# First eight tiles of edge weights read as one broadcast row in place of 128 stored rows, in a graph network kernel on eight cores

## The chip, the cores and the metric

The kernel runs on one Trainium2 chip, on all 8 cores, each of which handles its own share of the batch. The metric is the device time of one launch in microseconds, taken from the slowest core. Cores 0 to 3 are one die, 4 to 7 the other.

## The reference

For every graph of a batch of 64 (128 nodes, 64 features), the reference runs a two-layer network on every pair of nodes (128 x 128 edges), weights each edge's result by the adjacency value, sums over one node of the pair, and runs three small node layers and a layer norm on the result:

```python
e_in = jnp.concatenate([innode, outnode], axis=-1)
node2edge = jax.nn.relu(e_in @ W_e1 + b_e1)
edge2edge = jax.nn.relu(node2edge @ W_e2 + b_e2)
out = jnp.einsum('bij,bijh->bjh', adj, edge2edge)
out = jax.nn.relu(out @ W_n1 + b_n1)
out = jax.nn.relu(out @ W_n2 + b_n2)
out = jnp.concatenate([x, out], axis=-1) @ W_out + b_out
x = _layernorm(x + out, axis=-1)
```

Everything is float32. Each core has 8 graphs.

## The kernel before

**Tiles and pairs.** The 128 hidden channels lie on the 128 partitions. A tile is 8 target nodes j by 128 source nodes i, so a graph has 16 tiles and a core 128 tiles. Two tiles are a pair (64 on a core); the first edge layer, the transfers of edge weights and the ring `y_ring` go by pairs, the rest by tiles.

**What one pair costs each engine.** The first edge layer is separable: each core computes v and u per node once (L496, L497, later L508), and GpSimd adds them for all edges of a pair with one instruction (L272, 128x2048). ScalarE applies the relu to the pair in place (L311). TensorE multiplies each half tile with `W_e2` into PSUM (L533), ring `z_ps` of three tiles. VectorE (L445) takes max(z, -b) times the edge weights of `adj_wide` and sums them over i with the instruction's accumulator; three couples of nodes of a tile go through one 128x256 instruction each, the other two nodes through one 128x128 instruction each. For the couples ScalarE sums the first node of each again (L321), and the second is found by difference on GpSimd (L256, L283). The first four tiles' first layer is made in small pieces by VectorE (L413) and ScalarE (L293), so that TensorE can start while GpSimd begins at pair 2. After every two graphs the node layers and the norm are slipped in between.

**The edge weights.** VectorE needs an edge weight on all 128 partitions, as every hidden channel uses the same one. `adj_wide` is a ring in SBUF of `A_RING` = 12 chunks, each of two tiles (8 KB on each partition, 1 MB in all). SyncE issues all transfers on one queue, in the order in which its program writes them:

- `adj_chunk(c)` (L213 to L219) reads chunk c from `adj_t` in HBM: the source is one row of 2048 numbers, and `partition_broadcast` names it 128 times, once for each partition. From chunk 12 on it first waits for the ring slot to be freed (`z_free`).
- `first_tile(t)` (L209 to L211), for tiles 0 to 7 alone, reads from a tensor of its own, `adj_first`, in which the host has stored each tile's row 128 times (L635, L636), so that every partition's 4 KB is read from an address of its own. Each tile is its own transfer of 512 KB with its own semaphore `tile_in[t]`.

The order on SyncE (L227 to L248) is: the first weights, the edge layer's weights, tiles 0 to 4, `x_sb` (260 KB, all nodes' features), tiles 5 to 7, then chunks 4, 5, 6, after chunk 6 the node weights (161 and 33 KB), chunks 7 to 12, after chunk 12 `adj_nat` (512 KB), then the rest of the chunks with the outputs in between. VectorE waits for the data in `adj_landed` (L421): for tiles 0 to 7 on each tile's semaphore, from tile 8 on once for each chunk. `x_sb` is first needed by TensorE after tile 6 (`PE_VU`, L502).

Of the kernel before, what the change touches and what calls it, by code (L numbers as in the profile page):

```python
# [11 lines left out]
TJ = 8  # L12
# [3 lines left out]
P_RING = 4  # L16
A_RING = 12
CHUNK = 2
FIRST_TILES = 8
COUPLES, LATE_COUPLES, END_COUPLES, MORE_FROM = 3, 4, 2, 4  # L20
POOL_REST = 4
FIRST_Y = 4
# [4 lines left out]
DMA = 16  # L27
# [8 lines left out]
DVE_NORM = (29, 30, 30, 31, 31)  # L36


def build_gnn(nc, x_ones, adj_t, adj_n, adj_first, pack, edge_pack, node_pack, out_pack, out):
    K, B, N = x_ones.shape  # L40
    F = K - 1
    H = edge_pack.shape[0]
    TILES = N // TJ
    PAIRS = TILES // 2
    ALL = TILES * B
    CHUNKS = ALL // CHUNK
    HALF = BANK // N
    assert N == 128 and H == 128 and TJ == 2 * HALF and TILES % CHUNK == 0 and FIRST_TILES % CHUNK == 0
    assert sum(GROUPS, ()) == tuple(range(B)) and all(len(g) <= 2 for g in GROUPS)

    with ExitStack() as ctx:  # L51
        def sb(name, shape, dt=F32):
            return ctx.enter_context(nc.sbuf_tensor(name, shape, dt))
# [4 lines left out]
        def sem(name):  # L58
            return ctx.enter_context(nc.semaphore(name))
# [18 lines left out]
        x_sb = sb("x_sb", [K, B, N])  # L78
        adj_nat = sb("adj_nat", [N, B, N])
        adj_wide = sb("adj_wide", [H, A_RING, CHUNK, TJ, N])  # L80
# [30 lines left out]
        x_in = sem("x_in")  # L111
# [2 lines left out]
        root_in_set = sem("root_in_set")  # L114
        zeros_set = sem("zeros_set")
        eps_set = sem("eps_set")
        tile_in = [sem(f"tile_in_{t}") for t in range(FIRST_TILES)]
        adj_in = [sem(f"adj_in_{s}") for s in range(A_RING)]
        vu_done = sem("vu_done")
        first_saved = sem("first_saved")  # L120
# [71 lines left out]
        def freed(tile, half):  # L192

            return 2 * tile + half + 1
# [12 lines left out]
        @block.sync  # L207
        def _(sp):
            def first_tile(t):  # L209
                dst = adj_wide[:, t // CHUNK, t % CHUNK].rearrange("p j i -> p (j i)")  # L210
                sp.dma_start(dst, adj_first[t]).then_inc(tile_in[t], DMA)  # L211

            def adj_chunk(c):  # L213
                if c >= A_RING:
                    sp.wait_ge(z_free, freed((c - A_RING) * CHUNK + CHUNK - 1, 1))
                b, q = divmod(c, TILES // CHUNK)
                src = adj_t[b, q * CHUNK * TJ:(q + 1) * CHUNK * TJ, :].rearrange("j i -> (j i)")
                sp.dma_start(adj_wide[:, c % A_RING].rearrange("p t j i -> p (t j i)"),
                             src.partition_broadcast(H)).then_inc(adj_in[c % A_RING], DMA)  # L219

            def store(g):
                first, size = GROUPS[g][0], len(GROUPS[g])
                sp.wait_ge(norm_step, NORM * (g + 1))
                sp.dma_start(out[first:first + size].rearrange("b n f -> n b f"), y_out[:, g % 2, 0:size, :]
                             ).then_inc(stored[g % 2], DMA)

            sp.dma_start(first_pack[:], pack).then_inc(first_pack_in, DMA)  # L227
            sp.dma_start(edge_sb[:], edge_pack).then_inc(edge_pack_in, DMA)
            for t in range(5):
                first_tile(t)  # L230
            sp.dma_start(x_sb[:], x_ones).then_inc(x_in, DMA)
            for t in range(5, FIRST_TILES):
                first_tile(t)
            for c in range(FIRST_TILES // CHUNK, CHUNKS):
                adj_chunk(c)
                if c == 6:
                    sp.dma_start(node_sb[:], node_pack).then_inc(node_pack_in, DMA)
                    sp.dma_start(out_sb[:], out_pack).then_inc(out_pack_in, DMA)
                if c == 12:
                    sp.dma_start(adj_nat[:], adj_n).then_inc(adj_nat_in, DMA)  # L240
                if c == 40:
                    store(0)
                if c == 56:
                    store(1)
            for g in range(2, LAST + 1):
                store(g)
            sp.wait_ge(stored[0], DMA * (LAST // 2 + 1))
            sp.wait_ge(stored[1], DMA * ((LAST + 1) // 2))  # L248
# [155 lines left out]
        def _(dve):  # L404
# [5 lines left out]
            for tile, nodes in ((0, DVE_FIRST), (1, DVE_FIRST), (3, range(TJ))):  # L410
                for n in nodes:
                    j = tile * TJ + n
# [7 lines left out]

            def adj_landed(tile):  # L421
                c = tile // CHUNK
                if tile < FIRST_TILES:
                    dve.wait_ge(tile_in[tile], DMA)
                elif tile % CHUNK == 0:
                    dve.wait_ge(adj_in[c % A_RING], DMA * (c // A_RING + (c % A_RING >= FIRST_TILES // CHUNK)))

            def adj_of(tile):
                return adj_wide[:, tile // CHUNK % A_RING, tile % CHUNK]
# [49 lines left out]
            for b in range(B):  # L479
                for t in range(TILES):  # L480
                    tile = TILES * b + t
                    adj_landed(tile)
                    for half in range(2):
                        edges(tile, half)
                        for step, at in enumerate(DVE_NORM):
                            if b in ends and ends[b] < LAST - 1 and at == 2 * t + half:
                                norm(ends[b], step)
# [158 lines left out]
```

## Time and profile before

| What | us |
|---|---|
| median of 3 runs | 252.55 |
| lowest and highest of them | 251.51 and 253.43 |
| the profiled execution, its own time | 250.23 |
| its span, first to last instruction, slowest core (core 1) | 248.4 |
| spans of all cores | 247.3 to 248.4 |

The profile is one execution, taken on all cores; unless another core is named, rows are of core 1, the slowest. The time of the profiled execution is 1.8 us above its span, which is what lies outside the first and last instruction. Times in a view are counted from the span's start. The clock of TensorE as granted is on average 0.988 to 0.993 of full speed on every core.

### The profile page before, as it was taken

The numbers are of one execution on the slowest core, as the hardware profiler recorded it, in microseconds if no ns is written. First come the engines' busy times: TensorE is split into PE (matmuls) and PEld (weight loads), VectorE is DVE, ScalarE is ACT, GpSimd is POOL, SyncE is SP. The second block draws the span as 40 slices with busy tenths as digits, with TensorE's granted clock in tenths as the row PEclk, the third lists the DMA queues.
The fourth block names the chain that finished last, engine by engine and source line by source line (L and its number), as shares of the span: only waits on it lengthen the run. The fifth ranks groups of instructions, "written<-read, shape, count | busy, mean of one in ns | idle before, by whom it ended". The sixth has DMA issues, their size and how long they took to land.

```text
span 248.4 us, 3846 instructions; the slowest of 8 cores (247.3 to 248.4 us)
## 1 busy us (share of the span) xinstructions
PE 238.9 (96%) x601; PEld 111.8 (45%) x601; DVE 234.9 (95%) x1314; ACT 234.8 (95%) x921; POOL 223.9 (90%) x77
## 2 busy tenths in 40 slices
PE   5999999999999999999999999999999999999962
PEld 2345444454445454444444445444444445444431
DVE  2999979999999999999999999999999999999981
ACT  5898998999999999999999999999999999999992
POOL 2999999999999999999999999999999999997000
PEclk9999999999999999999999999999999999999996
DMA  4999987999999999999999999999999999700000
GB/s 114 311 307 329 297 306 293 321 317 319 323 317 303 302 335 298 351 348 330 336 347 331 331 326 331 314 319 339 330 326 339 326 343 298 268 36 0 3 0 11
DMA packets 11587, 68.78 MB, mean 277 GB/s; under 512 B 2279, under 2 KB 2665, under 8 KB 3882
## 3 DMA queue, kind: packets, MB, share of 16 engines
q1 hardware_dynamic: 11562, 68.53, 84.9%
q14 instruction: 20, 0.16, 0.3%
q8 instruction: 5, 0.08, 0.2%
HBM read 68.26 MB, written 0.26 MB: 276 GB/s over the span
## 4 chain that ended last, share of the span: by engine, by line
POOL 82%; issue 13%; PE 1%; DMA 1%; ACT 1%; DVE 0%; POOLq 0%
POOL y_ring L272 81%; DMA first_pack<-pack 1%; POOL agg L256 1%; PE act_bank L496 0%; ACT node L351 0%; PE z_ps L577 0%; PE act_bank L568 0%; PE act_bank L564 0%; PE act_bank L497 0%; ACT first_vu L369 0%; DVE y_out L475 0%; POOL out_sb L277 0%; ACT z_ps L365 0%; POOLq L51 0%; ACT squares L360 0%
## 5 line engine op out<-in xcount | busy, mean ns | idle before, releaser
L533 PE MATMUL z_ps<-y_ring,edge_sb 128*128 128x512 f32 x510 | 225.1, 599 | 1.3 <-ACT y_ring L293 1.3
L272 POOL TENSOR_TENSOR y_ring<-vu 128x2048 f32<-128x2048 f32 x56 | 200.2, 3623 | 0.0
L445 DVE SCALAR_TENSOR_TENSOR prod<-z_ps,neg_b_e,adj_wide 128x256 f32<-128x256 f32 x394 | 169.4, 486 | 2.9 <-DMA adj_wide<-adj_t 1.8
L533 PEld LDWEIGHTS z_ps<-y_ring,edge_sb 128*128 128x128 f32 x510 | 97.3, 192 | 117.3 <-issue 99.8
L311 ACT ACTIVATE y_ring<-y_ring 128x2048 f32<-128x2048 f32 x62 | 120.4, 1942 | 0.9 <-POOL y_ring L272 0.7
L321 ACT ACTIVATE prod<-prod 128x128 f32<-128x128 f32 x394 | 108.1, 349 | 3.1 <-DVE z_ps L445 1.5
L321 ACT ACTIVATION_READ_ACCUMULATOR prod<-prod 128x1 f32 x394 | 79.0, 209 | 0.0
L445 DVE SCALAR_TENSOR_TENSOR z_ps<-z_ps,neg_b_e,adj_wide 128x128 f32<-128x128 f32 x236 | 74.4, 360 | 0.0
L445 DVE DVE_READ_ACCUMULATOR prod<-z_ps,neg_b_e,adj_wide 128x1 f32 x394 | 35.1, 89 | 0.0
L445 DVE DVE_READ_ACCUMULATOR z_ps<-z_ps,neg_b_e,adj_wide 128x1 f32 x236 | 34.7, 147 | 0.0
L272 POOL TENSOR_TENSOR y_ring<-first_vu 128x2048 f32<-128x2048 f32 x6 | 21.4, 3609 | 4.4 <-ACT first_vu L369 4.4
L256 POOL TENSOR_TENSOR agg<-agg 128x48 f32<-128x48 f32 (+2 forms) x9 | 2.4, 272 | 13.5 <-ACT agg L327 13.5
L413 DVE TENSOR_SCALAR y_ring<-act_bank,first_vu 128x128 f32<-128x128 f32 x16 | 4.2, 340 | 3.6 <-ACT first_vu L369 3.6
L293 ACT ACTIVATE y_ring<-first_vu 128x128 f32<-128x128 f32 x16 | 4.8, 388 | 0.0
L456 DVE TENSOR_SCALAR var<-total 128x1 f32<-128x1 f32 x8 | 0.9, 151 | 3.6 <-ACT squares L360 3.6
L351 ACT ACTIVATE node<-node_bank,node_sb 128x256 f32<-128x256 f32 (+1 forms) x8 | 4.2, 525 | 0.0
L508 PEld LDWEIGHTS node_bank<-x_sb,first_pack 65*128 65x128 f32 x16 | 2.9, 190 | 2.1 <-issue 1.9
L508 PE MATMUL node_bank<-x_sb,first_pack 65*128 65x256 f32 (+1 forms) x16 | 3.7, 352 | 0.0
L302 ACT ACTIVATE vu<-node_bank 128x512 f32<-128x512 f32 (+1 forms) x4 | 2.2, 544 | 1.3 <-PE node_bank L508 1.3
L543 PEld LDWEIGHTS node_bank<-out_sb,x_sb 65*128 65x128 f32 x14 | 2.4, 191 | 1.9 <-issue 1.4
L577 PE MATMUL node_bank<-node_sb,node 128*128 128x64 f32 x14 | 2.7, 275 | 0.0
L582 PE MATMUL z_ps<-zeros 128*128 128x512 bf16 x3 | 1.5, 625 | 1.2 <-DVE zeros L406 1.2
(65 smaller groups left out, 44.8 us busy)
## 6 DMA issues: line engine op xcount, KB each, us to landing
adj_wide<-adj_t SPq DMA_DIRECT2D x60, 1024.0 KB, 29.7
adj_wide<-adj_first SPq DMA_DIRECT2D x8, 512.0 KB, 10.4
adj_nat<-adj_n SPq DMA_DIRECT2D x1, 512.0 KB, 32.1
x_sb<-x_ones SPq DMA_DIRECT2D x1, 260.0 KB
out<-y_out SPq DMA_DIRECT2D x3, 64.0 KB, 23.7
node_sb<-node_pack SPq DMA_DIRECT2D x1, 161.0 KB, 22.9
first_pack<-pack SPq DMA_DIRECT2D x1, 97.5 KB
edge_sb<-edge_pack SPq DMA_DIRECT2D x1, 64.5 KB, 2.3
```

The lines of the kernel that those rows point to most:

```text
L256: ins = nc.gpsimd.tensor_tensor(second, second, first, ALU.subtract)
L272: nc.gpsimd.tensor_tensor(y, each_v, each_u, ALU.add).then_inc(y_sum, 1)
L293: ins = nc.scalar.activation(y_ring[:, tile // 2, tile % 2 * TJ + n, :], first_vu[:, 0, :], ACT.Relu, bias=first_vu[:, 1, j:j + 1])
L311: nc.scalar.activation(slot, slot, ACT.Relu).then_inc(y_ready, 1)
L321: ins = nc.scalar.activation(p, p, ACT.Copy, accum_out=to)
L351: nc.scalar.activation(dst[:, 0:cols], node_ps(g)[:, 0:cols], ACT.Relu, bias=bias).then_inc(node_act, 1)
L413: ins = nc.vector.tensor_scalar(y_ring[:, tile // 2, tile % 2 * TJ + n, :], first_ps[:, 0:N], first_vu[:, 1, j:j + 1], 0.0, ALU.add, ALU.max)
L445: ins = nc.vector.scalar_tensor_tensor(out=prod[:, tile % P_RING, n:last + 1, :] if paired(tile, n) else e, in0=e, scalar=neg_b_e2[:], in1 ...
L508: ins = nc.tensor.matmul(node_bank[:, side * 2 * N:(side * 2 + hi - lo) * N], w, flat(x_sb[:, lo:hi]), start=True, stop=True)
L533: nc.tensor.matmul(rows(z), w_e2, rows(y), start=True, stop=True).then_inc(z_ready, 1)
L543: nc.tensor.matmul(dev_ps(g)[:, k * F:(k + 1) * F], x_sb[:, b, :], w_out_x, start=True, stop=False)
L577: mm = nc.tensor.matmul(dev_ps(g)[:, k * F:(k + 1) * F], node2[:, k * N:(k + 1) * N], w_out_h, start=False, stop=True)
```

## The change

Tiles 0 to 3 are still read singly, each with its own semaphore, but from `adj_t`, as one row broadcast to 128 partitions. Tiles 4 to 7 become chunks 2 and 3 and are read by `adj_chunk`, two tiles in one transfer with one semaphore. `x_sb` is issued after chunk 2. The tensor `adj_first` is gone. The constant `FIRST_TILES` (8) becomes `SINGLE` (4).

```diff
-FIRST_TILES = 8
+SINGLE = 4
...
             def first_tile(t):
-                dst = adj_wide[:, t // CHUNK, t % CHUNK].rearrange("p j i -> p (j i)")
-                sp.dma_start(dst, adj_first[t]).then_inc(tile_in[t], DMA)
+                src = adj_t[0, t * TJ:(t + 1) * TJ, :].rearrange("j i -> (j i)")
+                sp.dma_start(adj_wide[:, t // CHUNK, t % CHUNK].rearrange("p j i -> p (j i)"),
+                             src.partition_broadcast(H)).then_inc(tile_in[t], DMA)
...
-            for t in range(5):
+            for t in range(SINGLE):
                 first_tile(t)
-            sp.dma_start(x_sb[:], x_ones).then_inc(x_in, DMA)
-            for t in range(5, FIRST_TILES):
-                first_tile(t)
-            for c in range(FIRST_TILES // CHUNK, CHUNKS):
+            for c in range(SINGLE // CHUNK, CHUNKS):
                 adj_chunk(c)
+                if c == SINGLE // CHUNK:
+                    sp.dma_start(x_sb[:], x_ones).then_inc(x_in, DMA)
...
-                if tile < FIRST_TILES:
+                if tile < SINGLE:
                     dve.wait_ge(tile_in[tile], DMA)
                 elif tile % CHUNK == 0:
-                    dve.wait_ge(adj_in[c % A_RING], DMA * (c // A_RING + (c % A_RING >= FIRST_TILES // CHUNK)))
+                    dve.wait_ge(adj_in[c % A_RING], DMA * (c // A_RING + (c % A_RING >= SINGLE // CHUNK)))
...
-        adj_rows = adj_t[core * per_core, 0:FIRST_TILES * TJ].reshape(FIRST_TILES, 1, -1)
-        adj_first = np.broadcast_to(adj_rows, (FIRST_TILES, hidden, adj_rows.shape[2]))
```

The instructions of TensorE, VectorE, ScalarE and GpSimd and their order stay the same. SyncE's transfers at the start of its program, before with - and after with +:

```order
-L227 DMA first_pack<-pack 65x384
-L228 DMA edge_sb<-edge_pack 128x129
-L211 DMA adj_wide<-adj_first 128x1024 x5
-L231 DMA x_sb<-x_ones 65x1024
-L211 DMA adj_wide<-adj_first 128x1024 x3
-L218 DMA adj_wide<-adj_t 128x2048 x3
+L228 DMA first_pack<-pack 65x384
+L229 DMA edge_sb<-edge_pack 128x129
+L211 DMA adj_wide<-adj_t 128x1024 x4
+L219 DMA adj_wide<-adj_t 128x2048
+L235 DMA x_sb<-x_ones 65x1024
+L219 DMA adj_wide<-adj_t 128x2048 x4
```

Three single transfers ahead of `x_sb` and one behind are gone as such: tiles 4 and 5 are one transfer ahead of `x_sb`, and tiles 6 and 7 one behind it. Up to chunk 6 there are 12 transfers where there were 14 (counted with the first two), of the same bytes.

On VectorE only the waits differ. Tile 4 and the first instruction of tile 5, before:

```order
L445 SCALAR_TENSOR_TENSOR prod,agg<-z_ps,neg_b_e,adj_wide 128x256 [waits first_summed,z_ready,tile_in_4]
L445 SCALAR_TENSOR_TENSOR prod,agg<-z_ps,neg_b_e,adj_wide 128x256
L445 SCALAR_TENSOR_TENSOR prod,agg<-z_ps,neg_b_e,adj_wide 128x256 [waits z_ready]
L445 SCALAR_TENSOR_TENSOR z_ps,agg<-z_ps,neg_b_e,adj_wide 128x128 x2
L445 SCALAR_TENSOR_TENSOR prod,agg<-z_ps,neg_b_e,adj_wide 128x256 [waits first_summed,z_ready,tile_in_5]
```

And the same place after:

```order
L445 SCALAR_TENSOR_TENSOR prod,agg<-z_ps,neg_b_e,adj_wide 128x256 [waits first_summed,z_ready,adj_in_2]
L445 SCALAR_TENSOR_TENSOR prod,agg<-z_ps,neg_b_e,adj_wide 128x256
L445 SCALAR_TENSOR_TENSOR prod,agg<-z_ps,neg_b_e,adj_wide 128x256 [waits z_ready]
L445 SCALAR_TENSOR_TENSOR z_ps,agg<-z_ps,neg_b_e,adj_wide 128x128 x2
L445 SCALAR_TENSOR_TENSOR prod,agg<-z_ps,neg_b_e,adj_wide 128x256 [waits first_summed,z_ready]
```

Tile 4 now waits until both its own and tile 5's weights are there, and tile 5 waits for none; tiles 6 and 7 stand in the same way with chunk 3.

## Rows read from the trace of the kernel before

**Rows 1.** The page: the span, and busy time of each engine.
```profile
span 248.4 us, 3846 instructions; the slowest of 8 cores (247.3 to 248.4 us)
...
PE 238.9 (96%) x601; PEld 111.8 (45%) x601; DVE 234.9 (95%) x1314; ACT 234.8 (95%) x921; POOL 223.9 (90%) x77
```

**Rows 2.** The timeline of GpSimd alone, from 220 us on.
```profile
217.15 10.76 POOL L272 TENSOR_TENSOR y_ring<-vu 128x2048 f32<-128x2048 f32 x3
241.36 0.43 POOL L256 TENSOR_TENSOR agg<-agg 128x12 f32<-128x12 f32 x2 [13.45 <-ACT agg L327]
```

**Rows 3.** The waits of VectorE, core 1: us in total, times, longest.
```profile
DVE prod L445 <- DMA adj_wide<-adj_t: 1.8, 3, 1.4
...
DVE prod L445 <- DMA adj_wide<-adj_first: 0.4, 1, 0.4
DVE prod L445 <- PE z_ps L533: 0.4, 2, 0.2
```

**Rows 4.** The waits of VectorE on core 5.
```profile
DVE prod L445 <- DMA adj_wide<-adj_t: 2.2, 4, 0.8
DVE prod L445 <- DMA adj_wide<-adj_first: 1.3, 1, 1.3
```

**Rows 5.** Timeline of VectorE: start, length; in brackets idle before and releaser.
```profile
16.78 0.48 DVE L445 SCALAR_TENSOR_TENSOR prod<-z_ps,neg_b_e,adj_wide 128x256 f32<-128x256 f32 x1
...
18.54 0.48 DVE L445 SCALAR_TENSOR_TENSOR prod<-z_ps,neg_b_e,adj_wide 128x256 f32<-128x256 f32 x1
...
20.87 0.48 DVE L445 SCALAR_TENSOR_TENSOR prod<-z_ps,neg_b_e,adj_wide 128x256 f32<-128x256 f32 x1 [0.43 <-DMA adj_wide<-adj_first]
...
37.20 0.48 DVE L445 SCALAR_TENSOR_TENSOR prod<-z_ps,neg_b_e,adj_wide 128x256 f32<-128x256 f32 x1 [1.42 <-DMA adj_wide<-adj_t]
...
58.94 0.48 DVE L445 SCALAR_TENSOR_TENSOR prod<-z_ps,neg_b_e,adj_wide 128x256 f32<-128x256 f32 x1 [0.21 <-DMA adj_wide<-adj_t]
...
240.62 0.14 DVE L445 DVE_READ_ACCUMULATOR z_ps<-z_ps,neg_b_e,adj_wide 128x1 f32 x1
```

**Rows 6.** Single issues of SyncE: tiles 0, 3, 7, chunks 4, 13; us to landing.
```profile
L211 SPq DMA_DIRECT2D adj_wide<-adj_first x1: 417/417/417, 1.6 to 1.6; - x1
DMA to landing us min/median/max: 5.6/5.6/5.6
...
L211 SPq DMA_DIRECT2D adj_wide<-adj_first x1: 801/801/801, 3.0 to 3.0; - x1
DMA to landing us min/median/max: 9.9/9.9/9.9
...
L211 SPq DMA_DIRECT2D adj_wide<-adj_first x1: 695/695/695, 6.5 to 6.5; - x1
DMA to landing us min/median/max: 15.6/15.6/15.6
...
L218 SPq DMA_DIRECT2D adj_wide<-adj_t x1: 672/672/672, 7.2 to 7.2; - x1
DMA to landing us min/median/max: 17.5/17.5/17.5
...
L218 SPq DMA_DIRECT2D adj_wide<-adj_t x1: 526/526/526, 28.1 to 28.1; - x1
DMA to landing us min/median/max: 30.9/30.9/30.9
```

**Rows 7.** Stretches: length, busy of each engine, granted clock, DMA share, GB/s.
```profile
9.00:21.00 12.00, 12.00 (x27) 5.28 (x26) 11.15 (x63) 11.12 (x31) 12.00 (x4) 1.00 1.00 312
21.00:33.00 12.00, 12.00 (x33) 5.98 (x32) 11.74 (x65) 10.74 (x52) 12.00 (x4) 1.00 0.95 311
...
60.00:100.00 40.00, 40.00 (x107) 19.03 (x106) 39.92 (x229) 39.86 (x159) 40.00 (x13) 1.00 1.01 314
100.00:140.00 40.00, 40.00 (x97) 18.13 (x96) 40.00 (x229) 39.36 (x147) 40.00 (x14) 1.00 1.01 339
```

More of the change, by code:

```diff
@@ L36, with build_gnn @@
 DVE_NORM = (29, 30, 30, 31, 31)
-def build_gnn(nc, x_ones, adj_t, adj_n, adj_first, pack, edge_pack, node_pack, out_pack, out):
+def build_gnn(nc, x_ones, adj_t, adj_n, pack, edge_pack, node_pack, out_pack, out):
     K, B, N = x_ones.shape
@@ L47, in build_gnn @@
     HALF = BANK // N
-    assert N == 128 and H == 128 and TJ == 2 * HALF and TILES % CHUNK == 0 and FIRST_TILES % CHUNK == 0
+    assert N == 128 and H == 128 and TJ == 2 * HALF and TILES % CHUNK == 0
     assert sum(GROUPS, ()) == tuple(range(B)) and all(len(g) <= 2 for g in GROUPS)
@@ L116, in build_gnn @@
         eps_set = sem("eps_set")
-        tile_in = [sem(f"tile_in_{t}") for t in range(FIRST_TILES)]
+        tile_in = [sem(f"tile_in_{t}") for t in range(SINGLE)]
         adj_in = [sem(f"adj_in_{s}") for s in range(A_RING)]
@@ L634 @@
         pack = np.concatenate([for_v, for_u, x_ones[:, core * per_core]], axis=1)
-        adj_rows = adj_t[core * per_core, 0:FIRST_TILES * TJ].reshape(FIRST_TILES, 1, -1)
-        adj_first = np.broadcast_to(adj_rows, (FIRST_TILES, hidden, adj_rows.shape[2]))
         in_maps.append({"x_ones": laid(x_ones[:, mine]), "adj_t": laid(adj_t[mine]), "adj_n": laid(adj_n[:, mine]),
-                        "adj_first": laid(adj_first), "pack": laid(pack), **weights})
+                        "pack": laid(pack), **weights})
     nc = bacc.Bacc("TRN2", target_bir_lowering=False, num_devices=1)
```

## The prediction

> **What bounds the kernel now.** I began with the busy times [rows 1]. Four engines are between 90% and 96%, so the shares don't say which of them sets the end; that has to come from who waits. GpSimd is the one that the chain of waits names, but its last large add ends at 227.9 us (217.15 + 10.76) and it then idles 13.45 us for the end of the others [rows 2], so it isn't what ends last. VectorE has its last edge result at 240.8 us [rows 5], and the closing node layers follow within the remaining 7.6 us of the span. So the end is VectorE's: how much work it has, and how often it stands still.
>
> Its waits in the edge loop are few: 1.8 us in three waits for chunks of edge weights from `adj_t`, 0.4 us in one wait for a tile from `adj_first`, and 0.4 us for TensorE [rows 3]. VectorE has nothing else to do in those times and never idles otherwise between 60 and 140 us (39.92 and 40.00 busy of 40) [rows 7]. Thus every microsecond that a landing comes later than VectorE wants it goes to the end one for one, and what can be had by faster landings is capped at 1.8 + 0.4 = 2.2 us on core 1. Core 5, whose span the page's range puts at or below 248.4, has 2.2 + 1.3 = 3.5 us of such waits [rows 4].
>
> Where they stand matters as well [rows 5]: 0.43 us before tile 6 (20.87), 1.42 us at 37.20 (chunk 7), 0.21 us at 58.94 (chunk 13). The transfers are thus a bound from about 20 us until about 59 us, though the ones that change are all over at 22. A shift of the early landings moves the whole queue behind them, since the queue is never empty: chunk 13 is issued at 28.1 and lands 30.9 us later [rows 6].
>
> **The landings, and two ways to read a rate.** Tile 0 lands at 1.6 + 5.6 = 7.2 us, tile 3 at 3.0 + 9.9 = 12.9, tile 7 at 6.5 + 15.6 = 22.1, chunk 4 at 7.2 + 17.5 = 24.7, chunk 13 at 28.1 + 30.9 = 59.0 [rows 6]. From tile 0 to tile 7 that is 7 x 0.524 MB and `x_sb`'s 0.266, 3.94 MB in 14.9 us: 264 GB/s, all from rows of their own in HBM. From chunk 4 to chunk 13 it is 9 x 1.049 MB, the node weights' 0.193 and `adj_nat`'s 0.524, 10.15 MB in 34.3 us: 296 GB/s, nearly all broadcast. By landings, broadcasting is 12% faster. By bytes moved it isn't: 312 GB/s in 9 to 21 us, where mostly `adj_first` is read, 311 in 21 to 33, and 314 and 339 later [rows 7]. The difference is that a transfer counts as landed when the last of the 16 DMA engines is done with its share, and the fast ones run ahead into later transfers; this spread builds up during whatever comes first.
>
> **The change part by part.**
>
> Tiles 4 to 7 as two chunks. If their landings went at the broadcast rate, the 2.36 MB from tile 3's landing to tile 7's (4 x 0.524 + 0.266) would take 2.36 / 296 = 8.0 us where they take 22.1 - 12.9 = 9.2: 1.2 us earlier. If the bytes moved are what counts, 312 against 311, nothing. The direct measure is the bytes moved, and the landings contain the spread, which any first transfer would meet; so I take a third of the 1.2, 0.4 us. Both ends, 0 and -1.2, stay in the range.
>
> Joining two tiles in one wait. VectorE begins tile 4 at 16.78 and tile 5 at 18.54, so a tile takes 1.76 us, a pair 3.52 [rows 5]. Tile 4 now waits for tile 5's bytes too. With `x_sb` behind them, chunk 2 ends 0.266 / 0.312 = 0.9 us before the place where tile 5 landed; about at 16.4, which is in time. Chunk 3 lands where tile 7 did, 22.1 or up to 1.2 earlier, but VectorE wants tile 6 at 20.44 (20.87 - 0.43): it waits 0.5 to 1.7 us, in place of 0.43. That is covered by the later waits: from 22.1 it would want chunk 4 at 22.1 + 3.52 = 25.6, which lands at 24.7, and chunk 7 at 22.1 + 4 x 3.52 = 36.2, and that lands at 37.2. So VectorE still comes to chunk 7 before its weights, and the longer wait at tile 6 only shortens the one at 37.2. Cost zero; if all landings behind tile 7 came early (the cover gone), up to 1.3 us (1.7 - 0.4).
>
> The first four tiles, now one 4 KB row each read by all 16 DMA engines. VectorE wants them late enough: it starts tile 4 at 16.78, so tile 3 at about 15.0, and that landed at 12.9. A delay of these tiles by themselves up to 2 us would cost nothing; but as the queue is one, their bytes delay everything behind. No row shows a broadcast at the moment when the engines start together. The nearest is the broadcast in the middle, no slower than separate rows: I take 0. The ends are 1.2 us gained, as for tiles 4 to 7, and 2.7 us lost (the rival below).
>
> SyncE's issues. Tile 0 goes out at 1.6 and chunk 4 at 7.2; one issue takes 0.4 to 0.8 us, of a tile or of a chunk [rows 6]. With two transfers fewer chunk 4 is issued about 1.2 us earlier, into a queue that holds 17.5 us of work for it: 0. `x_sb` is issued behind five tiles' worth plus one; it is needed by TensorE only after tile 6, at some 20 us, and lands before tile 7's 22.1 by 1.05 MB, 3.4 us, so at 18.7: 0. TensorE, ScalarE and GpSimd have the same instructions in the same order. GpSimd runs through without a stop until 227.9 and is 13 us ahead at the end, so it won't bind whichever way VectorE moves.
>
> **The sum.** 0.4 us gained from the profiled execution's 250.23 (span 248.4 and 1.8 around it) gives 249.8. The profiled execution was 2.3 us below the median of the runs, 252.55; against that median, with which a new run will be compared, the forecast is 252.55 - 0.4 = 252.15, say 252.2 us. About 1% (2.5 us) is what a measurement of this kernel can tell from no change, so the forecast is no change.
>
> **The rivals.**
>
> Slower: a hot row at the start. At 3.5 us all 16 DMA engines begin together on the same 4 KB, with nothing yet to spread them; in the trace of before, the broadcasts begin only after some 20 us of other transfers, when the engines stand far apart in the queue. If reading one small stretch of HBM from everywhere is slow while they go in step, the early landings stretch. For the price I double the loss that the landings of `adj_first` already have against the bytes moved (264 of 312 is 0.85): 264 x 0.85 = 224 GB/s, 3.94 MB in 17.6 us in place of 14.9, so 2.7 us on the way to every later landing, as there is no slack behind them. That gives 252.55 + 2.7 = 255.2. It decides as soon as the delay at tile 7 passes the 0.4 us that I count as gained. For it: nothing excludes it, and the landings are late from the first tile on. Against it: 128 reads of one 8 KB row move 314 to 339 GB/s for 80 us without a sign of trouble [rows 7]. The Trainium skill (DMA: Bandwidth & Descriptors, section on latency and other measured facts) reports copies whose partitions' rows lie a large power of two apart running at down to half the rate, and offers as an unverified reason that streams in lock step meet in the same HBM channel. A pitch of zero would be the extreme of that, but the rows of this trace contradict it for engines that are already spread; none shows it for the start.
>
> Faster: all eight tiles gain. If landings of broadcast tiles go at 296 GB/s from the first, 3.94 MB take 13.3 in place of 14.9 us, and chunk 7 lands 1.6 us earlier; with the remaining waits going too, the cap of 2.2 us on core 1 is reached: 250.3. For it: the two landing rates; the Trainium skill's rules for kernel authors on the same page ask for 1 MiB or more in a transfer, which the two chunks now have; by itself that rule says that 512 KB transfers pay a fixed cost, but here eight were queued behind each other, where such a cost is hidden. Against it: equal GB/s in both stretches.
>
> Not what it says: the joined waits cost what the cover hides. Should the later landings come early enough, the longer wait at tile 6 stands alone: up to +1.3, 253.9, less whatever made the landings early. I give it little.
>
> **Chances.** The forecast (between -1.2 and +0.5 us) 0.52; hot row 0.30; all eight gain 0.10; the joined wait 0.08. The range takes the cap of the gain at the low end, 250.3, and the hot row with a little over it at the high end, 255.6; what is left out is a strong hot row, about 1 in 8, and the little beyond the cap on cores that waited longer. Faster by over 1% would need more than the cap, 0.05; slower by over 1% is most of the hot row, 0.25; the rest, 0.70, is within 1%.
>
> **What would show it.** Right: tile 7's weights (chunk 3) land between 20.9 and 22.1 us, chunk 7 near 37, VectorE's waits for edge weights sum to 1.0 to 2.2 us with one of 0.5 to 1.7 us before tile 6, the GB/s from 9 to 21 us stay near 312, and the last edge result is within 1 us of 240.8. Hot row: tile 0 lands well after 7.2 or the landings of tiles 1 to 3 lie further apart than 1.9 us each, the GB/s up to 21 us are under 290, and VectorE's waits stand before tiles 0 to 8. The forecast is wrong if GpSimd or ScalarE shows new waits in the first 60 us, or if chunk 13 lands more than 1.2 us off 59.0.

## The result, and the profile after

The changed kernel takes 255.54 us (median of 4 runs, 253.43 to 256.81) against 252.51 us: a ratio of 1.0127 with a 95% interval of 1.0081 to 1.0173, 3.0 us slower. The forecast was 252.2. Its rival of a row that is slow to read when every DMA engine asks for it had named 255.2. Measured again later (e9 below), the same kernel came out at 1.0067 (1.0024 to 1.0109): the loss is there both times, and the two intervals overlap. Some executions run in a slower state, in which the cores of a die show a lower clock; the ratios of this document leave them out, the medians don't.

The profiled execution took 255.52 us. Its slowest core is now core 0, not core 1, so both kernels are read on core 0 below. The page after has the same work, and one number that has grown, VectorE's idle time in front of its 128x256 instructions (8.8 us in all, then what ended it):

```profile
span 253.7 us, 3844 instructions; the slowest of 8 cores (247.9 to 253.7 us)
...
PE 240.7 (95%) x601; PEld 109.4 (43%) x601; DVE 234.7 (92%) x1314; ACT 235.8 (93%) x921; POOL 224.0 (88%) x77
...
L445 DVE SCALAR_TENSOR_TENSOR prod<-z_ps,neg_b_e,adj_wide 128x256 f32<-128x256 f32 x394 | 168.7, 479 | 8.8 <-DMA adj_wide<-adj_t 8.3
```

VectorE is busy 234.7 us where it was 234.9 [rows 1]: no work came or went. It waits 8.3 us for edge weights where core 1 before waited 2.2 [rows 3]. The kernel before on core 0, whose span was 247.3 us, had 2.0 us of such waits (us in total, times, longest):

```profile
DVE prod L445 <- DMA adj_wide<-adj_t: 1.8, 3, 1.0
...
DVE prod L445 <- DMA adj_wide<-adj_first: 0.2, 1, 0.2
```

So core 0 waits 6.3 us more and its span is 6.4 us longer. That is the slowest core of one execution; the medians differ by 3.0 us, and the mean of the eight cores went from 2.0 to 4.4 us of such waits.

VectorE's timeline after, core 0, has five of the six waits in these rows; the bracket is the idle time before the instruction, as in [rows 5]:

```profile
17.49 0.48 DVE L445 SCALAR_TENSOR_TENSOR prod<-z_ps,neg_b_e,adj_wide 128x256 f32<-128x256 f32 x1 [0.59 <-DMA adj_wide<-adj_t]
...
22.81 0.48 DVE L445 SCALAR_TENSOR_TENSOR prod<-z_ps,neg_b_e,adj_wide 128x256 f32<-128x256 f32 x1 [1.65 <-DMA adj_wide<-adj_t]
...
37.47 0.48 DVE L445 SCALAR_TENSOR_TENSOR prod<-z_ps,neg_b_e,adj_wide 128x256 f32<-128x256 f32 x1 [0.41 <-DMA adj_wide<-adj_t]
...
62.60 0.48 DVE L445 SCALAR_TENSOR_TENSOR prod<-z_ps,neg_b_e,adj_wide 128x256 f32<-128x256 f32 x1 [3.59 <-DMA adj_wide<-adj_t]
...
168.95 0.48 DVE L445 SCALAR_TENSOR_TENSOR prod<-z_ps,neg_b_e,adj_wide 128x256 f32<-128x256 f32 x1 [1.90 <-DMA adj_wide<-adj_t]
```

Two stand at the changed transfers (tile 4 at 17.49, tile 6 at 22.81), 2.2 us together. The other 6 us stand at chunks that both kernels read in the same way, the largest at chunk 13 (3.59 us) and one as late as 169 us.

The issues of tile 0, tile 3, chunk 3 (tiles 6 and 7) and chunk 13 after, on core 0, with us to landing, answer to [rows 6]; their landings are 8.8, 14.4, 22.8 and 62.5 us:

```profile
L211 SPq DMA_DIRECT2D adj_wide<-adj_t x1: 424/424/424, 1.6 to 1.6; - x1
DMA to landing us min/median/max: 7.2/7.2/7.2
...
L211 SPq DMA_DIRECT2D adj_wide<-adj_t x1: 655/655/655, 3.0 to 3.0; - x1
DMA to landing us min/median/max: 11.4/11.4/11.4
...
L219 SPq DMA_DIRECT2D adj_wide<-adj_t x1: 674/674/674, 5.8 to 5.8; - x1
DMA to landing us min/median/max: 17.0/17.0/17.0
...
L219 SPq DMA_DIRECT2D adj_wide<-adj_t x1: 770/770/770, 28.8 to 28.8; - x1
DMA to landing us min/median/max: 33.7/33.7/33.7
```

On the same core before, tile 3 landed at 12.7 us (3.0 + 9.7), and tile 7 and chunk 13 at 20.9 and 57.2:

```profile
L211 SPq DMA_DIRECT2D adj_wide<-adj_first x1: 468/468/468, 6.2 to 6.2; - x1
DMA to landing us min/median/max: 14.7/14.7/14.7
...
L218 SPq DMA_DIRECT2D adj_wide<-adj_t x1: 492/492/492, 26.6 to 26.6; - x1
DMA to landing us min/median/max: 30.6/30.6/30.6
```

Tile 3 is thus 1.7 us late and tile 7 is 1.9 us late. The lag then stays between 1.6 and 2.8 us down to chunk 11 (51.5 us in place of 49.0), is 3.3 at chunk 12, and 5.3 at chunk 13. So the loss of the first tiles is carried down the queue, and some 3 us of lag are added to it around chunks 12 and 13. Already the very first tile lands 1.6 us later than the 7.2 of [rows 6]. The stretches of core 0 say why (last columns: granted clock, share of time in which the DMA engines are busy, GB/s). First before, then after:

```profile
3.00:9.00 6.00, 4.71 (x9) 2.38 (x10) 4.39 (x18) 4.81 (x17) 4.38 (x2) 1.00 0.94 270
9.00:21.00 12.00, 12.00 (x31) 5.81 (x30) 11.83 (x67) 11.12 (x31) 12.00 (x4) 1.00 1.01 318
21.00:33.00 12.00, 12.00 (x31) 5.69 (x30) 11.39 (x67) 11.69 (x53) 12.00 (x4) 1.00 1.00 298
```

```profile
3.00:9.00 6.00, 4.65 (x8) 2.44 (x9) 4.27 (x17) 4.66 (x16) 4.22 (x2) 1.00 0.93 160
9.00:21.00 12.00, 12.00 (x27) 5.31 (x26) 10.93 (x60) 11.12 (x30) 12.00 (x4) 1.00 1.02 305
21.00:33.00 12.00, 12.00 (x33) 5.96 (x32) 10.35 (x59) 10.69 (x51) 12.00 (x4) 1.00 0.94 286
```

In 3 to 9 us the DMA engines are as busy as before (0.93 and 0.94) and move 160 in place of 270 GB/s: the same packets take longer. That is (270 - 160) x 6 us = 0.66 MB behind, and at some 300 GB/s 2.2 us. Core 0 is the worst case: the mean of the eight cores went from 250 to 206 GB/s in 3 to 9 us, 0.9 us by the same working. GpSimd ends its last large add at 232.4 us (221.66 + 10.74) and then idles 14.64 us, so it doesn't bind here either ([rows 2] before):

```profile
221.66 10.74 POOL L272 TENSOR_TENSOR y_ring<-vu 128x2048 f32<-128x2048 f32 x3
247.04 0.43 POOL L256 TENSOR_TENSOR agg<-agg 128x12 f32<-128x12 f32 x2 [14.64 <-ACT agg L327]
```

### The profile page after: what moved, and what is told of

The parts are those of the page before. It is cut to its first block, busy times and chain, and to the rows that moved or that the text cites. A ratio compares the mean times of both kernels' runs of the same rounds, so it can differ in the third digit from the quotient of the medians.

```text
span 253.7 us, 3844 instructions; the slowest of 8 cores (247.9 to 253.7 us)
## 1 busy us (share of the span) xinstructions
PE 240.7 (95%) x601; PEld 109.4 (43%) x601; DVE 234.7 (92%) x1314; ACT 235.8 (93%) x921; POOL 224.0 (88%) x77
## 4 chain that ended last, share of the span: by engine, by line
DMA 34%; PE 26%; POOL 15%; DVE 12%; issue 8%; SPq 2%; ACT 1%; POOLq 0%
DMA adj_wide<-adj_t 34%; PE z_ps L533 25%; POOL y_ring L272 14%; DVE prod L445 8%; DVE z_ps L445 4%; SPq L211 1%; ACT y_ring L311 1%; SPq L219 1%; POOL agg L256 0%; ACT node L351 0%; SPq L235 0%; PE act_bank L568 0%; PE act_bank L564 0%; PE z_ps L577 0%; PE node_bank L577 0%
## 5 line engine op out<-in xcount | busy, mean ns | idle before, releaser
L533 PEld LDWEIGHTS z_ps<-y_ring,edge_sb 128*128 128x128 f32 x510 | 95.2, 192 | 124.5 <-issue 83.1
L321 ACT ACTIVATION_READ_ACCUMULATOR prod<-prod 128x1 f32 x394 | 77.3, 205 | 0.0
L445 DVE DVE_READ_ACCUMULATOR z_ps<-z_ps,neg_b_e,adj_wide 128x1 f32 x236 | 33.6, 142 | 0.0
L445 DVE DVE_READ_ACCUMULATOR prod<-z_ps,neg_b_e,adj_wide 128x1 f32 x394 | 32.6, 83 | 0.0
L543 PE MATMUL node_bank<-out_sb,x_sb 65*128 65x64 f32 x14 | 2.6, 266 | 0.3 <-ACT node L351 0.3
```

What stands on the lines that cost most here:

```text
L321: ins = nc.scalar.activation(p, p, ACT.Copy, accum_out=to)
L445: ins = nc.vector.scalar_tensor_tensor(out=prod[:, tile % P_RING, n:last + 1, :] if paired(tile, n) else e, in0=e, scalar=neg_b_e2[:], in1 ...
L533: nc.tensor.matmul(rows(z), w_e2, rows(y), start=True, stop=True).then_inc(z_ready, 1)
L543: nc.tensor.matmul(dev_ps(g)[:, k * F:(k + 1) * F], x_sb[:, b, :], w_out_x, start=True, stop=False)
```

## The experiments

Three theories stood against each other at first. A: a row is hot only at the start, while all DMA engines ask for it together. B: joining tiles 4 to 7 costs, by its longer waits or the order. C: one row read 128 times is slower than 128 stored rows wherever it stands in the queue. Two more came up on the way: D (e8), a row of 4 KB is worse than one of 8 KB, and E (e9 to e11), the loss shows only where the chip at hand supplies weights scarcely. The ratios are to the kernel before, taken in the same call on the same chip; four calls went to three chips (the first and the fourth to the same), on which the kernel before took 253.3, 250.9, 253.8 and 252.2 us. "Stored" means read from 128 equal rows in HBM.

| Run | Call | Stored | us | ratio (95% interval) |
|---|---|---|---|---|
| e1 | 1 | tiles 0 to 3 | 254.68 | 1.0061 (1.0024 to 1.0098) |
| e2 | 1 | tiles 0 to 7, joined as after | 254.34 | 1.0032 (0.9993 to 1.0071) |
| e3 | 1 | none, eight single tiles as before | 257.30 | 1.0168 (1.0118 to 1.0219) |
| e4 | 1 | tiles 4 to 7 | 254.65 | 1.0044 (1.0009 to 1.0080) |
| e5 | 2 | tiles 0 and 1 | 250.45 | 0.9989 (0.9964 to 1.0014) |
| e6 | 2 | chunks 0 to 11 | 249.93 | 0.9959 (0.9940 to 0.9979) |
| e7 | 2 | none, x_sb first | 250.21 | 0.9978 (0.9958 to 0.9998) |
| e8 | 2 | none, no single tiles | 250.72 | 0.9989 (0.9961 to 1.0018) |
| e9 | 3 | none, the changed kernel | 255.55 | 1.0067 (1.0024 to 1.0109) |
| e10 | 3 | none, e3 again | 256.65 | 1.0138 (1.0067 to 1.0208) |
| e11 | 3 | none, e7 again | 253.86 | 0.9995 (0.9953 to 1.0037) |
| e12 | 3 | chunks 0 to 11, e6 again | 250.10 | 0.9878 (0.9820 to 0.9935) |
| e13 | 4 | tiles 0 and 1, e5 again | 252.76 | 1.0038 (1.0009 to 1.0066) |
| e14 | 4 | chunks 2 to 11 | 250.39 | 0.9932 (0.9906 to 0.9959) |
| e15 | 4 | none: first row of each stored tensor | 256.90 | 1.0207 (1.0159 to 1.0254) |
| e16 | 4 | chunks 0 to 19 | 250.02 | 0.9912 (0.9878 to 0.9946) |

**Which part costs (e1 to e4).** e3 is the kernel before with nothing but the source of the eight tiles changed:

```diff
-                sp.dma_start(dst, adj_first[t]).then_inc(tile_in[t], DMA)
+                src = adj_t[0, t * TJ:(t + 1) * TJ, :].rearrange("j i -> (j i)")
+                sp.dma_start(dst, src.partition_broadcast(H)).then_inc(tile_in[t], DMA)
```

> The kernel before with its eight single transfers and its order, the source alone changed to one broadcast row. Theories A and C: as the changed kernel, ratio 1.008 to 1.017, and 160 to 240 GB/s in 3 to 9 us. Theory B: as the kernel before, within 0.3%.

It is the slowest of the call, 1.7% above the kernel before, so the source by itself is enough. Nothing else differs between the two. e2 has the changed kernel's transfers and order and the stored source for all eight tiles; e1 and e4 for one half each:

```diff
                 src = adj_t[...].rearrange("j i -> (j i)").partition_broadcast(H)
+                if t in STORED_TILES:       # e1, e2: 0 to 3
+                    src = adj_first[STORED_TILES.index(t)]
...
+                if c in STORED_CHUNKS:      # e2, e4: chunks 2 and 3
+                    src = adj_pairs[STORED_CHUNKS.index(c)]
```

> The changed kernel's transfers and order (four single tiles, two chunks, x_sb after chunk 2), all eight tiles from 128 stored rows each. Theories A and C: as the kernel before, ratio 0.997 to 1.003. Theory B (joining and order): as the changed kernel, 1.010 or above.

> The changed kernel, with tiles 0 to 3 read from 128 stored rows again; tiles 4 to 7 stay two broadcast chunks. Theory A (a hot row at the start: 16 DMA engines that begin together on one 4 KB row): the time is back at the kernel before, ratio 0.997 to 1.003, and the GB/s of 3 to 9 us are back at 226 to 272. Theory B (the joined transfers and waits of tiles 4 to 7): stays at 1.010 or above. Theory C (one broadcast row is slower than 128 rows wherever it is read early): about half of the loss stays, 1.004 to 1.008.

> The changed kernel, with tiles 4 to 7 (chunks 2 and 3) from 128 stored rows, tiles 0 to 3 one broadcast row. Theory A (start only): the loss stays, 1.008 or above, since the first 6 us are as in the changed kernel. Theory C: about half of it, 1.004 to 1.008. Theory B: 1.010 or above.

e2's interval reaches from no loss to 0.7%: theory B's 1.010 is excluded, a small price of joining is not. e1 and e4 each lose about half a per cent against the kernel before, whichever half is broadcast. That e1 isn't back at 0.997 to 1.003 is as C expected, but weak evidence against A: against e2, which has the same order and everything stored, e1 loses 0.3% and e4 0.1%, well inside their intervals. The times don't separate the two halves. The GB/s do, in the table further down: with tiles 4 to 7 alone broadcast, e1 moves 300 GB/s in 9 to 21 us where e2 moves 314.

**Start against size, on a chip with room (e5 to e8).** e6 stores the first 12 chunks; e7 moves `x_sb` ahead of tile 0; e8 sets `SINGLE` to 0, so that tiles 0 to 3 come as two chunks too:

```diff
             sp.dma_start(edge_sb[:], edge_pack).then_inc(edge_pack_in, DMA)
+            sp.dma_start(x_sb[:], x_ones).then_inc(x_in, DMA)      # e7
...
-                if c == SINGLE // CHUNK:                           # e7
-                    sp.dma_start(x_sb[:], x_ones).then_inc(x_in, DMA)
...
-SINGLE = 4
+SINGLE = 0                                                         # e8
...
-                if c == SINGLE // CHUNK:
+                if c == 2:                                         # e8
```

> The changed kernel with tiles 0 and 1 alone from 128 stored rows, tiles 2 to 7 broadcast. Theory A (the row is hot only while the DMA engines stand together, just after the start): two stored tiles are enough to get past it, so the result is that of four stored tiles, ratio 1.004 to 1.008, with 226 GB/s or more in 3 to 9 us. Theory C (each MB read early costs more as a broadcast, wherever it stands): only a quarter of the loss is gone, 1.008 to 1.011.

> The changed kernel's order with the first 12 chunks (24 tiles, 12 MB) all from 128 stored rows each. Theory C: eight more chunks gain more of the same, until the waits for edge weights (2 to 3 us) are gone: ratio 0.988 to 0.996 and chunk 13 lands before 56 us. Theory A: nothing more than for eight stored tiles, 1.000 to 1.006, chunk 13 at 57 to 59 us.

> The changed kernel with x_sb (260 KB, 65 rows of their own) issued before tile 0, all tiles broadcast. Theory A: x_sb spreads the engines before the first broadcast row, the start's loss shrinks, ratio 1.004 to 1.010, though tile 0 lands some 0.9 us later than it would. Theory C: as the changed kernel, 1.010 to 1.017.

> The changed kernel with tiles 0 to 3 read as two chunks too: one 8 KB row 128 times in place of a 4 KB row, no single tiles. Theory D (a row of 4 KB is hotter than one of 8 KB, as it lies on fewer places of the HBM): GB/s of 3 to 9 us at 226 or above; tile 0 lands after 9.1 us and costs up to 1 us, ratio 1.004 to 1.010. Theories A and C: 160 to 240 GB/s as in the changed kernel and the later tile 0 on top, 1.012 to 1.020.

e5, e7 and e8 came out at or just below the kernel before, outside of everything expected of them. The chip was the reason to suspect: the kernel before took 250.9 us here, near the 250.0 below which, as e6 and e16 show, no more stored rows bring it. e6 was faster by 0.4%, at the upper end of what C had named, and its 12 runs lie within 249.75 and 250.14. These four decide little, except that stored rows gain beyond tile 7. Theory D stays open too: e8 moved 230 GB/s in 3 to 9 us and 273 (236 to 336 by core) in 5 to 9, more than any other kernel that broadcasts all its first tiles, but none with 4 KB rows at the same place stood beside it on this chip (e7 has `x_sb` in front, and moved 181 and 203).

**The same again where weights are short (e9 to e12).**

> The changed kernel as it is, beside the kernel before and the three others of this call on one chip. The first result said 1.0127. If the loss belongs to the kernel (theories A and C) it is 1.008 to 1.017 again; if it belongs to how tightly the chip at hand supplies weights (theory E: the loss shows only where a core waits for weights after tile 8, as the last call's chip, where the kernel before took 250.9 us and not 252.5 to 253.3, left less to lose), it follows the time of the kernel before: near 1.00 where that is at 250.9, near 1.013 where it is at 252.5 or more.

> Eight single broadcast tiles, as in the earlier run of this form (1.0168). Theory E: the largest ratio of this call, but under 1.005 if the kernel before takes 250.9 us here. Theories A and C: 1.010 or above whatever the chip.

> x_sb ahead of the broadcast tiles, as before. If its order is what helped (theory A), its ratio lies at least 0.003 below that of the changed kernel in this call; if the chip was what helped (theory E), within 0.002 of it.

> The first 12 chunks stored, as before (0.9959). Theory C: the lowest ratio of the call on any chip, 0.985 to 0.997, since stored rows are read faster than a broadcast one for as long as they last; by theory A it would be no better than the kernel before, 0.999 to 1.004.

With the kernel before at 253.8 us the differences are back: e12 is 1.2% faster than the kernel before, e9 0.7% and e10 1.4% slower. e9 still lies below what A and C named (1.008) and below the 1.013 that E named for such a chip; e10 and e12 lie within what was expected of C. That the loss goes with the chip fits these two calls and the one before, but each of two chips was met in one call only, and on the third the kernel before took 253.3 us in one call and 252.2 in another, so chip and occasion aren't told apart. e11 lies 0.7% below e9 with intervals that overlap a little; moving `x_sb` ahead may help, which would speak for a start cost beside C's.

**Repetition or place, and how far it goes (e13 to e16).** e15 has e12's tensors and takes only their first row:

```diff
-                    src = adj_first[STORED_TILES.index(t)]
+                    src = adj_first[STORED_TILES.index(t), 0].partition_broadcast(H)
...
-                    src = adj_pairs[STORED_CHUNKS.index(c)]
+                    src = adj_pairs[STORED_CHUNKS.index(c), 0].partition_broadcast(H)
```

> Twelve stored chunks' tensors kept in HBM, but each transfer reads only their first row, 128 times. If repetition is what costs, the ratio is that of the changed kernel, 1.005 to 1.015 on a chip where the kernel before takes 252.5 us or more (0.999 to 1.003 where it takes 250.9), and the GB/s of 21 to 33 us are near 300. If the place of the stored tensor was what helped, it is that of twelve stored chunks, 0.986 to 0.996, with 325 GB/s or more.

> Chunks 2 to 11 from stored rows, tiles 0 to 3 one broadcast row. Theory C: 10 of 12 MB stored, so nearly the gain of twelve stored chunks, within 0.003 of it (0.988 to 0.996 by the chip). Theory A with it: the first tiles' loss of up to 2 us comes on top, 0.996 to 1.002, and 150 to 240 GB/s in 3 to 9 us on several cores.

> The changed kernel with tiles 0 and 1 alone from stored rows (was 0.9989 on a chip where the kernel before took 250.9 us). On a chip where that takes 252.5 us or more: a start cost of its own (theory A) makes it 1.000 to 1.004; a cost per MB alone (theory C) 1.004 to 1.010. Where the kernel before is near 250.9 us, 0.998 to 1.002 by either, which tells nothing.

> The first 20 chunks (20 MB) from stored rows. Theory C: the waits for weights behind chunk 12 go too; since twelve stored chunks already reached 249.9 to 250.1 us, at most 0.2% below that: 249.5 to 250.1 us, with fewer high runs. If stored rows only help early on, the same as twelve, 250.0.

e15 is 2.1% slower than the kernel before and about 3% slower than e16 in the same call: reading from the stored tensor helps nothing when one row is taken 128 times, so repetition is what costs: over tiles 0 to 23 the two kernels differ in nothing else. It lost more than expected, and in 9 to 21 us it is slower than the changed kernel; its rows lie 0.5 and 1 MB apart where the changed kernel's are neighbours, and whether that is the reason stayed untried. In 21 to 33 us it moved 320 GB/s, between the 300 expected of repetition and the 325 expected of the place, so the place may count as well. And the price isn't paid on every core: cores 1, 2 and 4 of e15 moved 305, 307 and 324 GB/s in 9 to 21 us, about as e16 does there, and show no wait for weights; the other five moved 157 to 229 and carry the whole loss. The stretches of e15's slowest core, 6, show both the slow reads and what they do to VectorE, which is busy 5.93 of 12 us in 9 to 21:

```profile
5.00:9.00 4.00, 3.48 (x4) 1.50 (x5) 3.97 (x17) 4.00 (x15) 4.00 (x2) 1.00 0.65 146
9.00:21.00 12.00, 10.31 (x21) 3.87 (x19) 5.93 (x31) 8.63 (x23) 12.00 (x4) 1.00 1.03 157
21.00:33.00 12.00, 8.41 (x17) 3.76 (x18) 9.48 (x53) 8.00 (x32) 7.50 (x3) 0.86 0.97 317
```

And e16, its slowest core 3, all stored up to chunk 19 (the last row is for the most part past the landing of the stored chunks):

```profile
5.00:9.00 4.00, 3.57 (x5) 1.54 (x6) 3.96 (x17) 4.00 (x15) 4.00 (x2) 1.00 0.98 321
9.00:21.00 12.00, 12.00 (x27) 5.40 (x26) 11.50 (x63) 11.04 (x30) 12.00 (x4) 1.00 1.02 324
21.00:33.00 12.00, 12.00 (x32) 5.88 (x31) 11.31 (x63) 10.76 (x51) 12.00 (x4) 1.00 0.99 339
60.00:100.00 40.00, 40.00 (x107) 19.03 (x106) 38.87 (x219) 38.89 (x156) 40.00 (x13) 1.00 1.00 313
```

The GB/s of the same stretches over all eight cores, one row of that view for each core, as mean (lowest to highest):

| Run | 5 to 9 us | 9 to 21 us | 21 to 33 us | 60 to 100 us |
|---|---|---|---|---|
| before | 302 (289 to 309) | 313 (300 to 329) | 314 (294 to 343) | 312 (298 to 326) |
| after | 238 (172 to 290) | 300 (270 to 316) | 301 (284 to 326) | 308 (303 to 313) |
| e10, eight broadcast singly | 210 (126 to 274) | 298 (265 to 322) | 305 (294 to 313) | 303 (290 to 317) |
| e1, tiles 0 to 3 stored | 297 (271 to 322) | 300 (288 to 308) | 292 (279 to 308) | 306 (300 to 311) |
| e2, tiles 0 to 7 stored | 296 (275 to 320) | 314 (306 to 318) | 290 (272 to 305) | 306 (299 to 312) |
| e14, chunks 2 to 11 stored | 226 (148 to 293) | 337 (300 to 357) | 339 (334 to 350) | 316 (307 to 330) |
| e16, chunks 0 to 19 stored | 304 (291 to 321) | 324 (317 to 332) | 338 (332 to 346) | 319 (311 to 333) |
| e15, one row of each stored | 252 (146 to 332) | 241 (157 to 324) | 320 (314 to 325) | 311 (303 to 324) |

Two effects stand apart here. In 5 to 9 us, whoever of these reads the first tiles stored has about 300 GB/s (271 to 322 by core), and whoever broadcasts them 210 to 252 on average, with single cores down to 126 and others as fast as stored (290 in the changed kernel, 332 in e15). In 21 to 33 us, stored rows give 338, a broadcast 290 to 320; where both kinds have gone back to broadcasting, at 60 to 100 us, all are at 303 to 319. e14 has the first effect without the second, and e1 the second without the first.

e13, with two stored tiles, lies at 1.0038, at the edge between what A and C had named, and separates nothing. e14 lies within 0.003 of e16 (0.9932 and 0.9912), so in time the start by itself costs little once the chunks behind it come fast enough to make it up.

**Better than both.** e16 and e12 beat both kernels, by 0.9% and 1.2% against the kernel before. e16's slowest core has no wait for weights left (two of its other cores have one, of 0.9 and 0.3 us). What VectorE waits for in the edge loop is put down otherwise, and it is 2.6 us in all:

```profile
DVE prod L451 <- issue: 1.6, 3, 0.6
DVE prod L451 <- PE z_ps L539: 1.0, 4, 0.3
```

In the median, more stored rows give nothing from there: 20 stored chunks end at 250.02 us, 12 at 249.93 and 250.10. But two of the six runs of e12 took 252.50 and 253.80 us, and in the latter, which was the profiled one, core 5 waited 4.3 us for chunks that are broadcast, 3.5 of them at 167 us. Six of e16's seven runs lie within 249.92 and 250.21 us; whether the eight further chunks keep such runs away, so few runs don't show.

## Why the prediction was wrong

**The bound: right for a loss, not shown for a gain.** More waiting for weights went to the end one for one: on core 0 6.3 us more of it made the span 6.4 us longer. Less of it did not: e16's slowest core waits for no weights and has a span of 248.3 us, core 1 before waited 2.2 us and had 248.4 [rows 1], and VectorE's other waits had grown from 0.4 us [rows 3] to 2.6. What stops VectorE then no run shows. The cap of the gain had been put at 250.3, and the kernels with 12 and 20 stored chunks take 249.9 to 250.1 us. That the two agree is partly luck: the 2.2 us of waits were read in an execution of 250.23 us and taken off a median of 252.55.

**The first four tiles, "I take 0": the step that failed.** The prediction wrote that no row shows a broadcast when the engines start together, took the nearest row, the broadcast in the middle, "no slower than separate rows", and set the price to 0. The start moved 160 GB/s on core 0 in place of 270, 2.2 us, and over the eight cores 238 in place of 302 in 5 to 9 us; on core 0 tile 3 landed 1.7 us later and tile 7 1.9 us later than before. The bound that was kept for it, 2.7 us lost, was of that size. Of the signs named for it, two came: tile 0 was late (8.8 us), and from 3 to 21 us core 0 moved 257 GB/s (160 for 6 us and 305 for 12), under 290. The third came in part, as only 2.2 of the 8.3 us of waits stand before tiles 0 to 8.

**Tiles 4 to 7, a gain of 0.4 us: wrong in sign.** It rested on equal GB/s in two stretches of the kernel before, 312 in 9 to 21 us and 311 in 21 to 33 [rows 7], read as stored against broadcast. The comparison had no stored row in the same stretch. With one, e14 and e16 move 337 and 324 in 9 to 21 us and 339 and 338 in 21 to 33, against 300 and 301 after. A broadcast is some 10% slower there too. In 9 to 21 us the two kinds come near each other in other runs (313 and 314 stored, before and e2; 316 broadcast behind `x_sb`, e11); in 21 to 33 us they don't. The two landing rates of the prediction, 264 and 296 GB/s, pointed further the wrong way: the first contains the start of the queue and the second doesn't, as the prediction itself had noted of the spread. How much of the time these four tiles cost by themselves is not measured: e1 and e2 differ by less than their intervals.

**The joined wait: the number right, partly by luck.** Tile 6 was to wait 0.5 to 1.7 us and waited 1.65 on core 0. But chunk 3 landed at 22.8 us there, later than the 22.1 that the forecast allowed, VectorE asked for it later too, and tile 4, which was to be in time, waited 0.59 us: the late start is in both numbers. The cover that the forecast counted on, a smaller wait at chunk 7, was there on core 0 (0.41 us), and then the large wait at chunk 13 came on top. e2, with the joined transfers and stored rows, says that joining costs little (0.9993 to 1.0071) and doesn't prove that it costs nothing.

**The rival of a gain for all eight tiles** is out: the changed transfers lost time, and with stored rows (e2) the joining alone brought no gain that could be seen. Whether joining helps broadcast rows stayed open: the eight single ones of e3 and e10 came out slower than the changed kernel each time (1.0168 against 1.0127 in different calls, 1.0138 against 1.0067 in one), with intervals that overlap.

**SyncE's issues, `x_sb`, GpSimd: no cost seen.** GpSimd's idle time at the end is 14.64 us. But the place of `x_sb`, costed at nothing, may be worth something: ahead of tile 0 it gave 0.9995 (to 1.0037) against 1.0067 (from 1.0024) in one call.

**The rival, a hot row at the start.** It had the sign and nearly the size, 255.2 for 255.54, with a chance of 0.30. Its mechanism is half of what was found. It named the start alone; with the first four tiles stored and the next four broadcast, e1 still moves 300 GB/s in place of 314 (e2) in 9 to 21 us, and stored rows move more in 21 to 33 us as well. That the engines go in step there is not shown by any run; only the low rate is. And what was held against it, that broadcasts move 314 to 339 GB/s for 80 us "without a sign of trouble", was no evidence, as nothing showed what stored rows would move then. The rule that was cited beside it (the Trainium skill, DMA: Bandwidth & Descriptors, section on latency and other measured facts) reports copies that slow down when the partitions' rows lie a large power of two apart, and offers streams in lock step as an unverified reason. Whether that is the mechanism here no run shows.

**What stays open.** Why the largest waits stand at single later chunks on single cores: 3.59 us at chunk 13 and 1.90 us at 169 us on core 0, where the GB/s of the stretches are near those of the other cores. They aren't scattered. Over all cores of all profiled runs, 23 waits of 1.5 us or more for weights stand later than 50 us, and 16 of them, in eight traces, between 58 and 66 us. At least seven of these, this one among them, are for chunk 13, the first to be issued behind `adj_nat`. Three more stand at 167 to 169 us; the one on core 0 is for a chunk that was issued at 132.4 us, 8.7 us behind the one before it, with SyncE waiting for VectorE to free a slot of the ring. That the lead over VectorE was lost would explain why such places now show, not what makes them; no kernel with `adj_nat` elsewhere was run. Also open are why a repeated row is slower at all, why it is on some cores and not on others, and why e15 is slower than the changed kernel.

## What to carry to other kernels

A row that every partition needs can be stored in HBM once for each partition: where 128 reads of one row and 128 rows were compared in the same stretch, the stored rows moved about 10% more with all 8 cores reading (e16 against the changed kernel), and 30 to 35% more in 5 to 9 us (e1, e2 and e16, 296 to 304 GB/s, against e3, e4 and e14, 225 to 227, on one chip). It costs HBM room, and it pays only while the transfers bind: here storing the first 12 MB in place of 4 is worth 1.2% in one call and 0.4% in another. When a trace seems to show that a way of reading costs nothing, ask for the other way in the same stretch; equal rates in two different stretches compare the stretches too.

## What had not been expected of the hardware

- One row read 128 times is slower than 128 rows of the same bytes: 301 against 338 GB/s in 21 to 33 us (changed kernel and e16, mean of eight cores), and 238 against 304 in 5 to 9 us.
- That price differs by core: in e15 three cores moved 305 to 324 GB/s in 9 to 21 us and five 157 to 229, all broadcasting.
- The same kernel is short of weights to a different degree from call to call: it took 250.9 us on one chip and 252.2 to 253.8 on two others, and the changed kernel's kin lost nothing on the first. With 12 stored chunks it took 249.93 and 250.10 us on two of them.
- A long want of weights can cost TensorE its clock: in e15, core 6, VectorE was busy 5.93 of 12 us in 9 to 21 us, and TensorE's granted clock in the next 12 us was 0.86 of full on average, so part of the time was at the lower of its two levels. On core 5 TensorE did nothing from 21 to 23 us, and its clock was 0.50 of full from 23 to 27. But core 7, where VectorE was busy 5.71 of 12 us and TensorE 9.22, kept 1.00. The changed kernel in its first profile kept 1.00 throughout these stretches; in e9 two of its cores fell to 0.86 in 21 to 33 us.
